# Routing each token to its own expert in a fused scan and mixture kernel

**Profile.** How to read it: one execution, slowest core, us unless ns; L and a number is a source line. 1 busy time by engine, 2 the same in 40 slices (tenths; PEclk the granted TensorE clock), 3 DMA queues, 4 the chain that set the end, 5 groups by cost and what they waited for, 6 DMA issues and landing times.

```text
span 1043.2 us, 25656 instructions
## 1 busy us (share of the span) xinstructions
PE 1033.7 (99%) x8866; PEld 1009.7 (97%) x8866; DVE 711.1 (68%) x3928; ACT 527.1 (51%) x2565; POOL 165.6 (16%) x398
## 2 busy tenths in 40 slices
PE   8999999999999999999999999999999999999998
PEld 6799999999999999999999999999999999999998
DVE  5466776666767766767667767667766667677665
ACT  3354555555555555555555555545555545555454
POOL 1110111111111111111111111111111111111011
PEclk9999999999999999999999999999999999999999
DMA  8000000000000000000000000000000000000000
GB/s 306 1 2 4 4 1 4 4 4 4 4 2 4 4 4 4 4 2 4 4 4 3 4 2 4 4 4 3 2 4 4 4 4 4 2 4 4 4 3 6
DMA packets 6498, 11.68 MB, mean 11 GB/s; under 512 B 1180, under 2 KB 5602, under 8 KB 5986
## 3 DMA queue, kind: packets, MB, share of 16 engines
q1 hardware_dynamic: 6226, 9.66, 2.6%
q10 hardware_dynamic: 144, 0.39, 0.1%
HBM read 7.95 MB, written 2.10 MB: 10 GB/s over the span
## 4 chain that ended last, share of the span: by engine, by line
PE 97%; issue 2%; POOL 0%; DMA 0%; ACT 0%; DVE 0%; POOLq 0%; DVEq 0%
PE nr_bank L769 17%; PE y_bank L750 13%; PE nr_bank L765 11%; PE hid_bank_a L817 11%; PE y_bank L752 11%; PE hid_bank_b L820 10%; PE zs_bank L772 9%; PE zs_bank L728 7%; PE zs_bank L714 1%; PE hid_bank_a L733 1%; PE work L786 1%; PE nr_bank L704 1%; PE nr_bank L708 1%; PE work L789 1%; PE work L793 1%
## 5 line engine op out<-in xcount | busy, mean ns | idle before, releaser
L441 ACT ACTIVATE hid_a<-hid_bank_a,b_sb 128x128 f32<-128x128 f32 x499 | 183.0, 367 | 170.4 <-PE hid_bank_a L817 170.2
L769 PE MATMUL nr_bank<-h_scan,w_sb 128*128 128x96 f32 x1024 | 252.0, 331 | 0.0
L657 DVE TENSOR_SCALAR hid_b<-hid_bank_b,b_sb 128x128 f32<-128x128 f32 x499 | 175.0, 351 | 107.7 <-PE hid_bank_b L820 95.7
L750 PE MATMUL y_bank<-w_sb,hid_a 128*128 128x128 f32 x1024 | 222.0, 299 | 0.1
L752 PE MATMUL y_bank<-w_sb,hid_b 128*128 128x128 f32 x1024 | 198.0, 275 | 0.0
L817 PE MATMUL hid_bank_a<-h2T,w_sb 128*128 128x128 f32 x998 | 195.5, 278 | 0.0
L622 DVE TENSOR_TENSOR_SCAN nr_bank<-r_fac,nr_bank 128x16 f32<-128x16 f32 x512 | 99.9, 195 | 138.7 <-PE nr_bank L769 117.7
L820 PE MATMUL hid_bank_b<-h2T,w_sb 128*128 128x128 f32 x998 | 192.9, 275 | 0.0
L765 PE MATMUL nr_bank<-h_scan,w_sb 128*128 128x16 f32 x1024 | 191.5, 263 | 0.0
L413 ACT ACTIVATE z_fac<-zs_bank 128x16 f32<-128x16 f32 x512 | 98.2, 192 | 163.1 <-PE zs_bank L772 161.1
L772 PE MATMUL zs_bank<-h_scan,w_sb 128*128 128x64 f32 (+7 forms) x1024 | 177.8, 258 | 0.0
(11 more groups left out here) (112 smaller groups left out, 1164.0 us busy)
## 6 DMA issues: line engine op xcount, KB each, us to landing
w_sb<-in_w SPq DMA_DIRECT2D x2, 2048.0 KB, 16.6
out<-o_sb SPq DMA_DIRECT2D x32, 64.0 KB, 1.5
x_sb<-in_x SPq DMA_DIRECT2D x1, 1920.0 KB, 9.6
w_sb<-in_weights SPq DMA_DIRECT2D x1, 581.0 KB, 4.1
b_sb<-in_b SPq DMA_DIRECT2D x1, 512.0 KB, 10.1
w_sb<-in_weights ACTq DMA_DIRECT2D x1, 384.0 KB, 3.5
x_sb<-in_x SPq DMA_DIRECT2D x1, 128.0 KB, 3.4
const_sb<-in_const SPq DMA_DIRECT2D x1, 68.0 KB, 4.3
```

Source lines behind the costliest of these rows:

```text
L441: nc.scalar.activation(hid_a[:, s % 2, :], hidden(0, c, t, s), ACT.Relu, bias=b1_sb[:, u:u + 1]).then_inc(relu_a_ready, 1)
L657: nc.vector.tensor_scalar(hid_b[:, s % 2, :], hidden(1, c, t, s), b1_sb[:, u:u + 1], 0.0, ALU.add, ALU.max).then_inc(relu_b_ready, 1)
L750: mm(y, hid_a[:, s % 2, :], w2_sb[:, u:u + P], start=False, stop=True, skip_group_check=True)
L769: mm(n_pairs(q, t, N_WIDE)[:, :, 0], w_sb[:, W_HH + 2 * P:W_HH + 3 * P], h[:, 0:N_WIDE], start=False, stop=True, skip_group_check=True).th ...
```

**Timings so far.**

| what | value |
|---|---|
| time, median of 3 runs | 1044.86 us (1044.82 to 1045.34) |
| the profiled execution, its own time | 1045.1 us |
| its span in the trace | 1043.2 us |
| TensorE (PE) busy | 1033.7 us, 99% of the span |
| TensorE weight loads (PEld) busy | 1009.7 us, 97% |
| VectorE (DVE) busy | 711.1 us, 68% |
| ScalarE (ACT) busy | 527.1 us, 51% |
| GpSimd (POOL) busy | 165.6 us, 16% |
| chain that ended last, TensorE's share | 97% |
| mean granted TensorE clock | 1.000 of full speed |

**Reference program.**

```python
h = layernorm(x) * (1 + ca) + sa
def step(carry, inp):                       # 512 steps, one after the other
    h_ssm, h_rnn = carry
    h_ssm = silu(h_ssm @ A.T + bxt)
    y_ssm = h_ssm @ Cw.T + Cb + dxt
    h_r, h_z, h_n = split(h_rnn @ W_hh.T + b_hh, 3)
    r = sigmoid(i_r + h_r); z = sigmoid(i_z + h_z)
    n = tanh(i_n + r * h_n)
    h_rnn = (1.0 - z) * n + z * h_rnn
    return (h_ssm, h_rnn), g0 * y_ssm + g1 * (h_rnn @ proj_w.T + proj_b)
x = x + ga * scan(step, h)
h = layernorm(x) * (1 + cb) + sb
probs = softmax(h @ gate_w.T); expert = argmax(probs)
for e in range(8):                          # each token keeps one expert
    ye = relu(h @ w1[e] + b1[e]) @ w2[e] + b2[e]
    out += where(expert == e, ye * probs[e], 0)
x = x + gb * out
```

**Patch.** Tokens are sorted by expert. The first 31 tiles form five groups (6, 7, 7, 6 and 5 tiles). For each tile, two matmuls over the one-hot choice rank its tokens within their expert, and GpSimd scatters its rows by an indirect DMA into a buffer in DRAM in which each expert has its own blocks of 128 rows. When a group is complete, VectorE lays out its slots (ten short operations): a slot is one block of one expert, and a group of m tiles has m + 7 slots, 66 in all. SyncE reads a slot's expert and block into registers, copies that expert's weights (1156 f32 in each partition) from SBUF into one of seven SBUF buffers, loads the slot's rows and stores its result; GpSimd gathers the rows back for each tile. A slot is nine units on TensorE: X (transpose), A and C (first layer, two matmuls each), D and B (second layer, two each). `schedule()` puts at most two units, or tile matmuls, into a step while the scan runs, and `hold_clock` fills what is left. After the scan it puts in three for one tile's length and two from there on. Group k may start only after its last tile. The last tile goes through all eight experts with the weights read where they lie (64 units).

In the scan, h goes into a ring of 16 steps for each of two tiles, in the layout that the next step's scan reads, and the two VectorE copies are gone; ScalarE copies a tile's h out once. The state space has a PSUM bank and a sigmoid of its own, which no longer shares an instruction with z. N_WIDE goes from 96 to 32 columns, Z_WIDE from 64 to 32, and the state space matmul from 8 to 128. The modulation of both layer norms moves from GpSimd to VectorE, and the seeds of n from VectorE to ScalarE.

```diff
-R_WIDE, N_WIDE, Z_WIDE = 16, 96, 64
+R_WIDE, N_WIDE, Z_WIDE, S_WIDE = 16, 32, 32, 128
+HW = 32
+SIZE = [6, 7, 7, 6, 5]
+NBUF = 7
+MISC = (2, 2, 0, 0, 0, 0, 0, 1, 1, 1, 1, 1, 1, 1, 1, 0)
+ROOM = 2
+def dispatch_at(k, n):
+    at = (last_tile(k) + 2) * T
+    return at + (2 + n if at < NT * T else 1 + n // 3)
+def rows_at(k):
+    return dispatch_at(k, DISPATCH_STEPS - 1) + 1
+def schedule():
+    at, u, used = {}, 0, 0
+    def room(u):
+        if u >= NT * T:
+            return 3 if u < NT * T + T else 2
+        return ROOM - (MISC[u % T] if u >= T else 0)
+    for k in range(NG):
+        first, end = SLOT0[k], SLOT0[k + 1]
+        if k == NG - 1:
+            end += E
+        todo = [("X", first, 0)]
+        for n in range(first, end):
+            todo += [("A", n, 0), ("A", n, 1)]
+            if n > first:
+                todo += [("B", n - 1, 0), ("B", n - 1, 1)]
+            todo += [("C", n, 0), ("C", n, 1)]
+            if n + 1 < end and n + 1 < NSLOT:
+                todo += [("X", n + 1, 0)]
+            todo += [("D", n, 0), ("D", n, 1)]
+        todo += [("B", end - 1, 0), ("B", end - 1, 1)]
+        if rows_at(k) + 4 > u:
+            u, used = rows_at(k) + 4, 0
...
 # SyncE
+            def load_expert(n):
+                k, b = group_of_slot(n), n % NBUF
+                s = n - SLOT0[k]
+                ge(eng, y_ready, n - NBUF + 1)
+                eng.wait_ge(dispatch, DISPATCH_STEPS * (k + 1))
...
+                e = eng.value_load(expert[0:1, k, s:s + 1], min_val=0, max_val=E - 1)
+                eng.dma_start(wx[:, b:b + 1, :], w_all[:, bass.ds(e, 1), :]).then_inc(wx_loaded[b], 16)
...
+                at = block_of[n] = eng.value_load(place[0:1, k, s:s + 1], min_val=0, max_val=BLOCKS - 1)
+                eng.dma_start(xs_sb[:, b:b + 1, :], blocks(k)[:, bass.ds(at, 1), :]).then_inc(xs_loaded[b], 16)
...
 # ScalarE, one step
+                if exists(c):
+                    ge(eng, r_ready, g + 1)
+                    nc.scalar.activation(r_fac[:, t % 2, :, 1], r_cols(q, t), ACT.Sigmoid).then_inc(rn_ready, 1)
+                if 0 < g <= NT * T:
+                    ge(eng, s_ready, g)
...
+                    nc.scalar.activation(s_fac[0:SSM, :], s_cols(g - 1, SSM), ACT.Sigmoid).then_inc(s_fac_ready, 1)
+                late = [(kind, n) for place, (kind, n, second) in enumerate(UNITS.get(g - 1, []))
+                        if place > 0 and not second and kind in "XAC"]
+                for kind, n in late:
+                    leave_psum(kind, n)
...
+                    nc.scalar.activation(z_fac[:, t % 2, :, 2], z_cols(g), ACT.Sigmoid).then_inc(sig_ready, 1)
+                    ge(eng, pre_n_ready, g + 1)
+                    nc.scalar.activation(scan_data(pq, pt)..., ACT.Tanh).then_inc(tanh_ready, 1)
...
+                for kind, n, second in UNITS.get(g, [])[0:1]:
+                    if not second and kind in "XAC":
+                        leave_psum(kind, n)
 # VectorE, one step
-                        nc.vector.tensor_copy(nhn[:, 1 - k, :, 1], h_now(k))
-                        nc.vector.tensor_copy(h_hist[:, q, cols], h_now(k)).then_inc(hist_ready, 1)
+                    nc.vector.tensor_tensor_scan(h_ring[:, q, t, 0:3 * B],
+                                                 z_fac[:, k, :, :].rearrange("p b m -> p (b m)"),
+                                                 scan_data(pq, pt), 0.0, ALU.mult, ALU.add).then_inc(h_ready, 1)
...
+                # then, in order: tile work, place_rows, lay_out, the next tile's layer norm, the units' ReLUs
 # TensorE, one step
+                    mm(r_cols(q, t, R_WIDE), w_sb[:, W_HH:W_HH + P], h[:, 0:R_WIDE], ...).then_inc(r_ready, 1)
...
+                    mm(n_pairs(q, t, N_WIDE)[:, :, 0], w_sb[:, W_HH + 2 * P:W_HH + 3 * P], h[:, 0:N_WIDE], ...)
...
+                    mm(z, w_sb[:, W_HH + P:W_HH + 2 * P], h[:, 0:z.shape[1]], ...).then_inc(z_ready, 1)
+                tile_work(c, q, t, g)
+                units = UNITS.get(g, [])
+                for kind, n, second in units:
+                    unit(kind, n, second)
+                if exists(c):
+                    room = ROOM - (MISC[t] if c > 0 else t in (7, 8, 11, 12, 13)) - len(units)
+                    if room == 2:
+                        hold_clock(g, len(units), 2 * P)
+                    if room == 1:
+                        hold_clock(g, len(units), P)
...
+                    ge(eng, hs_ready, g)
...
+                    state_space(g, pq, pt).then_inc(s_ready, 1)
```

More of the change, by code:

```diff
@@ L53, with group_of_tile @@
 Y_S, Y_G, Y_R = 0, P, P + 2
-FFN0 = 10
 SEED_STEPS = 6
 BIAS_STEPS = 9
+SIZE = [6, 7, 7, 6, 5]
+NG = len(SIZE)
+FIRST = [sum(SIZE[:k]) for k in range(NG)]
+GMAX = max(SIZE)
+SMAX = GMAX + E - 1
+SLOT0 = [sum(SIZE[:k]) + k * (E - 1) for k in range(NG + 1)]
+NSLOT = SLOT0[NG]
+DISPATCH_STEPS = 10
+PLACE_STEPS = 5
+BLOCKS = -(-(E * GMAX + E - 1) // FC) * FC
+NBUF = 7
+ND = 4
+RING = 12
+W_EXP = 2 * FC * P + FC + P
+MISC = (2, 2, 0, 0, 0, 0, 0, 1, 1, 1, 1, 1, 1, 1, 1, 0)
+ROOM = 2
+def group_of_tile(j):
+    return max(k for k in range(NG) if FIRST[k] <= j)
@@ new lines, in group_of_slot, with last_tile, place_at, scatter_at @@
+def group_of_slot(n):
+    return max(k for k in range(NG) if SLOT0[k] <= n)
+def last_tile(k):
+    return FIRST[k] + SIZE[k] - 1
+NS = FIRST[-1] + SIZE[-1]
+def place_at(j, n):
+    if n < 2:
+        return (j + 2) * T - 1
+    return (j + 2) * T + (n - 2 if j + 2 < NT else 0)
+def dispatch_at(k, n):
+    at = (last_tile(k) + 2) * T
+    return at + (2 + n if at < NT * T else 1 + n // 3)
+def scatter_at(j):
+    return (j + 2) * T + (4 if j + 2 < NT else 0)
+def rows_at(k):
+    return dispatch_at(k, DISPATCH_STEPS - 1) + 1
@@ new lines, in schedule @@
+def schedule():
[20 more added lines that the diff above has]
+            u, used = rows_at(k) + 4, 0
+        for i, what in enumerate(todo):
+            if i == 1:
+                u, used = u + 1, 0
+            while used >= room(u):
+                u, used = u + 1, 0
+            at.setdefault(u, []).append(what)
+            used += 1
+    return at
@@ new lines, with final_steps @@
+UNITS = schedule()
+Y_STEP = {n: u for u, what in UNITS.items() for kind, n, second in what if kind == "B" and second}
+Y_AT = {u: n for n, u in Y_STEP.items()}
+def final_steps():
+    gather, final, u, f = {}, {}, 0, 0
+    for k in range(NG):
+        done = Y_STEP[SLOT0[k + 1] - 1]
+        for i in range(SIZE[k]):
+            u = max(u + 1, done + 4)
+            if u < NT * T:
+                u += (9 - u) % (T if k < 2 else T // 2)
+            if u >= NT * T:
+                u = max(u, gather[FIRST[k] + i - 1] + 5 if FIRST[k] + i else 0, NT * T + 9)
+            gather[FIRST[k] + i] = u
+            f = max(f + 1, u + (4 if u < NT * T else 8))
+            final[FIRST[k] + i] = f
+    return gather, final
@@ new lines, in adaln_kernel @@
+        onehot = sb("onehot", [P, NT, E], BF16)
+        row = sb("row", [P, E])
+        row_own = sb("row_own", [P, E])
+        next_row = sb("next_row", [P, NT, E])
+        over = sb("over", [P, E, GMAX])
+        n_slots = sb("n_slots", [P, E])
+        end_slot = sb("end_slot", [P, E])
+        pos_f = sb("pos_f", [P, 1])
+        pos = sb("pos", [P, NT], U32)
+        passed = sb("passed", [P, SMAX, E])
+        ended = sb("ended", [P, SMAX, E])
+        expert_f = sb("expert_f", [P, SMAX])
@@ L151, in adaln_kernel @@
         o_sb = sb("o_sb", [P, 2, P])
+        gate = sb("gate", [P, E])
+        acc = sb("acc", [P, P])
         nr_bank = [bank("nr_bank0"), bank("nr_bank1")]
-        zs_bank = bank("zs_bank")
+        z_bank, s_bank = bank("z_bank"), bank("s_bank")
         hid_bank = [bank("hid_bank_a"), bank("hid_bank_b")]
-        y_bank = [bank("y_bank0"), bank("y_bank1")]
+        y_bank = bank("y_bank")
         work = bank("work")
+        rows = [nc.dram_tensor(f"rows{g}", (BLOCKS * P, P), F32) for g in range(3)]
@@ L206, in exists, with steps, below @@
             return 0 <= tile < NT
[L208 to L233, removed]
+        def steps(step):
+            for u in range(U_END):
+                step(u, u // T, u // T % 2, u % T)
+        def below(n, b, m):
+            return len(range(b, n, m)) if n > b else 0
         def r_cols(q, t, width=B):
@@ L298, in _, with zero_rows @@
-            slots(slot)
+            for part, at, n in ((w1, 0, FC * P), (w2, FC * P, FC * P), (b1, 2 * FC * P, FC), (b2, 2 * FC * P + FC, P)):
+                eng.dma_start(w_all[:, :, at:at + n],
+                              part[:, :].rearrange("p (e n) -> p e n", e=E)).then_inc(w_all_loaded, 16)
+            eng.wait_ge(zeros_set, 1)
+            def zero_rows(g):
+                eng.dma_start(rows[g].ap().rearrange("(p s r) d -> p s (r d)", p=P, r=FC),
+                              zeros[:, :].unsqueeze(1).to_broadcast([P, BLOCKS // FC, BANK])
+                              ).then_inc(rows_zeroed[g], 16)
@@ new lines, in store_y @@
```

(183 more changed lines are left out.)

756 lines of the change are left out of this document (393 added, 363 removed).

**Outcome.** New time over old: 0.8049, so faster.

The changed kernel takes 841.83 us (median of four runs) against 1045.1 us: a ratio of 0.8049 (95% interval 0.8033 to 0.8065). The ratio goes by the three runs of 840.02 to 842.33 us; the fourth was slower, 868.44 us at a mean granted clock of 0.949. The profiled execution took 841.32 us, with a span of 839.5 us.

What follows compares the result with a forecast made beforehand. The prediction took TensorE's throughput as the bound before the change and the recurrence as what ends last after it. Start 18, 512 steps 763 and tail 60 us sum to 841 us; it predicted 840 us, range 800 to 888 us.

Steps and rivals of the forecast that it cites:

- TensorE's throughput bounds the kernel before: Scan before the change: TensorE busy throughout a 32.20 us tile, 140 f32 matmuls at 0.229 us each.
- the recurrence ends last: Scan step after the change: six matmuls leave TensorE 1.37 us, the recurrence's chain takes 1.40 to 1.47 us.
- 2.01 us that the forecast gave a step before: Scan step before the change: eight matmuls per step and some eleven for the tile make it 2.01 us.
- A step takes 1.49 us: Scan: chain of 1.40 to 1.47 us, some 0.05 us added for expert and layer norm operations; 512 steps are 763 us.
- 1.40 to 1.47: Scan step: r weight load to end of h scan, 1.47 us before, less up to 0.1 us for narrowing n.
- the narrower n matmul: Scan step: the scan at 31.59 waited for the 96-column n matmul; narrowing it should save up to 0.1 us.
- The start takes 18 us: Before the scan: the start stays near its 16 us, with two more for the clearing.
- The tail takes 60 us: After the scan: 225 matmuls at 0.229 us are 52 us, plus 8 us for dependent steps, weight copies and last store.
- The strongest way to the other side: Scan: in-order VectorE and ScalarE lists hold up the chain 0.45 us per step, about 1070 us; chance of slower 0.04.

**Why the prediction was right in its sum, and where its steps failed.**

The main cause of the gain: a step went from 1.973 to 1.453 us, because TensorE's list got shorter and because what then ended last, the way from one h to the next through TensorE, was shortened too, and both count only as long as the granted clock stays at its upper level (2.4 GHz). With half of the experts' matmuls gone and the old scan, a step took 1.702 us at full clock, 0.27 us less than the 1.973. The other 0.25 us come with the rest of the change, and are not fully divided. The state space's own, early sigmoid has a large part in them: put back behind the sigmoid of z, as an instruction of its own, it cost 0.21 us per step (1.654 against 1.445 us in the same stretch). TensorE's list also gets shorter once more, from some 6.7 matmuls in a step to six, as a tile's own matmuls now take the place of units. With the fillers left out the changed kernel took 1307.76 us, with its state space matmul at 8 instead of 128 columns 1359.83 us, one run each and both at half the clock for most of it: the gain of 203 us would have been a loss of 260 to 315 us.

- *TensorE's throughput bounds the kernel before; with two expert matmuls fewer per step the recurrence ends last.* Right, though the 2.01 us that the forecast gave a step before was read from a stretch a little longer than a tile; the mean step was 1.973 us. In the changed kernel the next r weights load 0.05 us after h, and a step with five matmuls took as long (1.44 us) as one with six.
- *A step takes 1.49 us.* Near: 1.453 us, and from the r load to the end of the h scan 1.40 us, the low end of the 1.40 to 1.47 that was forecast. Its reasons held only in part. The forecast gave the narrower n matmul up to 0.1 us; with n back at 96 columns a step took only 0.042 us more, because the tanh stands behind the sigmoid of z in ScalarE's list and that one waits for the z matmul anyway. What shortens the step more is not in the sum: in the old list the next r matmul stands behind the state space matmul, which waited for a sigmoid shared with z. The forecast took the 1.47 us from the r load to the end of the h scan as the chain, but in the very same trace the next r weights loaded at 32.65 us, 1.84 us after those at 30.81, behind the state space matmul and one of the next tile, which waited for the state:

```profile
32.21 0.30 PEld L714 LDWEIGHTS zs_bank<-h1T,w_sb 128*128 128x128 f32 x2 [0.41 <-DVE s_hist L633]
...
32.43 0.30 PEld L728 LDWEIGHTS zs_bank<-s_hist,ws_sb 128*128 128x128 f32 x2
...
32.65 0.30 PEld L765 LDWEIGHTS nr_bank<-h_scan,w_sb 128*128 128x128 f32 x2
```

  Measured from r to r, that step would have shown it.
- *The start takes 18 us: 16 us as before and two for the clearing.* It took 12.3 us. The 16 us were the end of the stretch that was read, which already holds the first steps of the scan: in the kernel before the first r weights load at 10.8 us, so that the change added 1.5 us. The clearing of the DRAM buffer (4096 KB) is issued only at 20.58 us, while the scan runs.
- *The tail takes 60 us: 52 us for 225 matmuls and 8 us of waits.* The matmuls were nearly right (433 instructions, some 217 matmuls, 50 us at 0.229), the waits were not: 82.5 us in all, some 33 us beyond the matmuls. This is the term that was mis-sized. By the same price, some 7 of the 33 us lie before 781 us, 12 between 781 and 800, and 13 behind. The largest single piece is a stand of 6.2 us, in which VectorE's list waits for a gathered tile while a ReLU that TensorE needs stands behind it:

```profile
DVE fin_g L989 <- DMA yg<-rows,pos: 7.2, 1, 7.2
...
PE hid_bank_b L1088 <- DVE hid_b L971: 7.0, 2, 6.2
```

  The gather was late because SyncE, which loads two transfers and stores one for each slot, goes through a slot in about 3.2 us in its program order, so that the store of group three's last slot left only at 782.17 us, 8.7 us after its result was ready. Behind the stand the clock was down:

```profile
782.00:789.00 7.00, 1.04 (x9) 0.85 (x8) 0.75 (x3) 0.73 (x2) 2.89 (x3) 0.94 0.73 245
789.00:798.50 9.50, 8.34 (x37) 7.81 (x37) 2.96 (x11) 2.01 (x6) 2.83 (x3) 0.51 0.69 232
```

  The theory that this wait alone makes the tail long fell: with VectorE's waits for group three's tiles put 18 steps later in its list TensorE ran through that stretch, and the kernel took 840.42 us, no measurable difference. Its tail was 78.9 us, only 3.6 us shorter, as another stand of 3 us with a low clock behind it followed, and its scan ended 3.3 us later, after the clock had fallen at about 746 us instead of 754. What holds the tail beyond that stays open.
- *The strongest way to the other side is the in-order lists of VectorE and ScalarE, at 1070 us.* In the scan this did not come: a step took 1.453 us and not the 1.94 of that case; such a list did stop TensorE in the tail, for the 6.2 us above. The larger risk is the clock, and it was not in the forecast at all, although the kernel before issues matmuls of 320 columns that nobody reads.

The sum came out (841 us forecast, 839.5 us of span) because a start and a scan that were 24 us too long met a tail that was 22.5 us too short; the number is better than its terms, and that is luck.

The recorded busy share tells neither bound here: PE reads 150.00 of 150.00 us in a stretch in which its list waits for h in most steps (the r weights load 0.3 to 0.47 us behind the state space's there, and not 0.22). The Trainium skill (Perfetto Trace Analysis, Tensor Engine Instruction) says that the end of a matmul is computed by the profiler and not observed; the rows agree, and the starts of the weight loads are the better witness.

**What to carry to other kernels.**

Measure a recurrence from a start to the same instruction's next start, with all that stands ahead of it in its engine's list; from its start to its own result is only a lower bound, and moving one small operation of another chain ahead was worth more here (0.21 us per step, by putting it back) than narrowing the chain's own matmul (0.042 us). When work is taken from TensorE, look at the granted clock before anything else: fillers and columns of zeros were worth more than the whole gain here, where a step with five matmuls took as long as one with six. After the last dependent step, price the tail by its transfers' and other engines' lists too, since TensorE's matmuls were only some 50 of its 82.5 us.

**What the runs showed of the hardware that was not expected.**

- Cutting the columns of two f32 matmuls from 96 and 64 to 32, at the same count of matmuls, took the granted clock of the kernel before, in one run, from 1.00 to 0.50 some 24 us into the run, and the time from 1045.5 to 1906.4 us. Its step went from 1.97 to 3.68 us.
- The clock stood at 1.00 or 0.50 for long stretches, 2.4 and 1.2 GHz. The Trainium skill (TensorE: Matmul & The Clock Gate, What's actually happening) describes a gate with these two levels and calls the lower one idle or cold. The traces agree on the levels; but in the run with narrow n and z weights were loading for 1723.8 of 1740 us at 0.50, so that TensorE's list was not idle there, and the measurement decides.
- Once down, it stayed down for the rest of the scan in all five runs that lost it early (at 16, 17, 24, between 200 and 250, and at 347 us), though two of them had run hundreds of microseconds at full clock with the same list. Each of the five was run once, the three with an edited changed kernel beside the kernel before alone; that their edits and not something else took the clock is likely, and not shown by repetition. In the changed kernel itself it fell at about 754 us, when the last tile's steps have five matmuls, and came back within some 10 us, when the scan was over and expert matmuls of 128 columns followed each other.
